# Attention: transposing a tile of scores four slots behind its product instead of five

## What was changed

The lag of the transposes goes from five slots to four, and each of the four groups of products with the values goes one slot to the front. The slots of the copy of `pv`, of the final transposes, of the raw products and of VectorE's work stay.

```diff
-        LAG = 5
+        LAG = 4
 
         def t_tiles(s, t):
             u, i = (s - 1, t - LAG) if t >= LAG else (s - 2, t + NT - LAG)
             return (u, (2 * i, 2 * i + 1)) if unit(u) else (u, ())
 
-        PV_AT = {7: (1, 0), 1: (2, 1), 3: (2, 2), 5: (2, 3)}
+        PV_AT = {6: (1, 0), 0: (2, 1), 2: (2, 2), 4: (2, 3)}
 
         PVS_AT, FIN_AT = 5, 6
```

## The computation

```python
x: (2, 1024, 128); 16 heads of 8; 64 positions to either side
Q, K, V = _heads(x @ Wq.T + bq), _heads(x @ Wk.T + bk), _heads(x @ Wv.T + bv)
scores = einsum('bhqd,bhkd->bhqk', Q, K) * scale
c2p = take_along_axis(einsum('bhqd,shd->bhqs', Q, pos_key) * scale, rel_pos)
p2c = swapaxes(take_along_axis(einsum('bhkd,shd->bhks', K, pos_query) * scale, p2c_pos))
probs = softmax(scores + c2p + p2c, axis=-1)
ctx = einsum('bhqk,bhkd->bhqd', probs, V)
x = layernorm(x + ctx @ Wo.T + bo)
x = layernorm(x + mixture_of_experts(x))       # 8 experts of 256, the best two of each token
```

## Where the time went without the edit

| what | value |
|---|---|
| median of 3 runs | 772.55 us (772.19 to 774.53) |
| profiled execution | 774.44 us, its span 772.6 us |
| TensorE busy | 704.9 us (91%) |
| VectorE busy | 606.5 us (78%) |
| ScalarE busy | 534.8 us (69%) |
| GpSimd busy | 489.4 us (63%) |
| exponentials (L1011, 512 of them) | 278.4 us busy |
| products with the values (L921, 1024 of them) | 136.4 us busy |

### Its profile

The page is one execution under the profiler, slowest core; times in us unless marked ns, Lnnn a source line. Parts: engine busy times, 40 slices in busy tenths (PEclk is TensorE's granted clock), DMA queues, the critical chain, the costliest instruction groups (busy, mean ns, idle before and its releaser), DMA issues. The chain is left out here.

```text
span 772.6 us, 17265 instructions
## 1 busy us (share of the span) xinstructions
PE 704.9 (91%) x5398; PEld 472.9 (61%) x5398; DVE 606.5 (78%) x1527; ACT 534.8 (69%) x972; POOL 489.4 (63%) x752
## 2 busy tenths in 40 slices
PE   5418499999999999999999999999999799999995
PEld 4216366666666666666666666666563578778783
DVE  4754698888888888888898998878889565877666
ACT  4621277777777777777777777777777678867665
POOL 8555585577656776587665689666616357756564
PEclk9859899999999999999999999999999999999999
DMA  7568878787777877887767787777850430033001
GB/s 197 116 200 236 268 217 249 231 260 218 222 229 236 255 222 219 239 260 216 223 203 234 233 241 209 218 224 204 252 143 1 141 134 1 1 112 109 2 0 55
DMA packets 171976, 139.67 MB, mean 181 GB/s; under 512 B 13360, under 2 KB 158320, under 8 KB 171888
## 3 DMA queue, kind: packets, MB, share of 16 engines
q1 hardware_dynamic: 170192, 135.54, 59.7%
q0 software_dynamic: 1120, 2.90, 1.5%
q10 hardware_dynamic: 576, 0.13, 0.1%
HBM read 97.38 MB, written 40.89 MB: 179 GB/s over the span
## 5 line engine op out<-in xcount | busy, mean ns | idle before, releaser
L1011 ACT ACTIVATE probs<-tps 128x512 f32<-128x512 f32 x512 | 278.4, 597 | 118.2 <-PE tps L884 97.1
L1112 DVE TENSOR_REDUCE st<-nat 128x1 f32<-128x640 f32 (+1 forms) x256 | 218.0, 852 | 0.0
L1108 DVE CUSTOM_DVE_ANT_0 near<-nat,skew 128x384 f32<-128x384 f32 (+1 forms) x256 | 133.0, 519 | 78.9 <-PE nat L849 50.4
L801 POOL TENSOR_SCALAR fix<-cmask,raw 128x128 f32<-128x128 f32 x248 | 88.5, 378 | 153.8 <-ACT raw L1033 153.8
L836 PE MATMUL nat<-kst,qst 126*128 126x192 bf16 (+7 forms) x1056 | 155.4, 270 | 10.5 <-DMA pskew<-skew_ring 7.5
L805 POOL TENSOR_TENSOR raw<-raw,fix 128x1024 f32<-128x1024 f32 x62 | 146.8, 2368 | 5.2
L877 PE MATMUL tps<-qst,kst 128*128 128x512 bf16 (+3 forms) x512 | 141.7, 306 | 1.8 <-ACT probs L1011 1.0
L921 PE MATMUL pv<-probs,vst 128*32 128x512 f32 x1024 | 136.4, 605 | 0.8 <-ACT probs L1011 0.8
L884 PE MATMUL tps<-ident,near 128*128 128x128 f32 x704 | 129.9, 274 | 0.0
L1354 POOL TENSOR_TENSOR h_lo<-hf,h_hi 128x512 fp32r<-128x512 f32 x62 | 86.4, 1412 | 58.7 <-ACT hf L1541 58.7
L836 PEld LDWEIGHTS nat<-kst,qst 126*128 126x128 bf16 x1056 | 79.3, 97 | 61.8 <-issue 31.2
(11 more groups left out here) (251 smaller groups left out, 1074.0 us busy)
## 6 DMA issues: line engine op xcount, KB each, us to landing
skew_ring<-raw SPq DMA_DIRECT2D x64, 512.0 KB, 4.0
skew<-skew_ring SPq DMA_DIRECT2D x32, 1024.0 KB, 6.3
pskew<-skew_ring SPq DMA_DIRECT2D x64, 512.0 KB, 6.4
probs<-gates_by_expert SPq DMA_DIRECT2D x4, 1536.0 KB, 9.1
kst<-kparts SPq DMA_DIRECT2D x32, 96.0 KB
skew_ring<-zeros SPq DMA_DIRECT2D x1, 2048.0 KB
kst<-kparts SPq DMA_DIRECT2D x32, 64.0 KB
raw<-in_L_ffn_W SPq DMA_DIRECT2D x2, 1024.0 KB, 10.5
```

The lines of the kernel that those rows point to most:

```text
L801: last = nc.gpsimd.tensor_scalar(fix[:, t, :], mask[:], r[:, kind, t, col:col + 1], 0.0, ALU.mult, ALU.add)
L1011: nc.scalar.activation(probs[:, n, :], tps[n % 2][:], ACT.Exp, scale=SCALE).then_inc(exp_done, 1)
L1108: nc.vector.tensor_tensor_reduce(out=near[u % 2][:, t, x0:x1], in0=nat[t % 2][:, 0:hi - lo], in1=skew[u % 2][:, t, x0:x1], scale=1.0, scal ...
L1112: nc.vector.reduce_max(st[:, t, 1:2], nat[t % 2][:, hi - lo:T], AX_X).then_inc(far_done, 1)
```

## Expected

TensorE was taken to bound the attention stage, busy 100.00 of 100 us. New waits of 0.3 us in 32 units cost 10 us, less 4 us won: 6 us slower, 778.5 us, between 770.5 and 785.

## Timing with the edit

The edit cost 5.5% of the run time.

| what | before | after |
|---|---|---|
| median | 772.66 us (772.19 to 774.53) | 815.19 us (814.32 to 816.73) |
| ratio | | 1.0548, 95% interval 1.0524 to 1.0572 |
| span of the profiled execution | 772.6 us | 813.9 us |
| TensorE busy in 200 to 300 us | 100.00 us | 93.16 us |
| a step in the middle | 15.88 us | 17.0 and 17.8 us in turn |

The kernel is 42.5 us slower. A step is measured here from one transpose of the maxima (L903) to the next. Before, the steps between 100 and 340 us take 15.88 us, all but one; after, they take 17.00 and 17.80 us in turn, so 1.5 us more on average. From the first such transpose to the last, 31 steps, it is 538.9 us instead of 494.8: 44.1 us more, which is the whole loss and a little over, as the stretch ahead of the first one is 1.9 us shorter and the one behind the last 0.9 us.

What follows compares the result with a forecast made beforehand.

Steps and rivals of the forecast that it cites:

- slot 1 was taken as covered: Slots without a product group had a maxima transpose, raw product or final transposes instead; afterwards only slots 5 and 7 lack these.
- The win expected in slot 1: TensorE's weight load waits 0.21 us for an exponential; at most 0.2 us won per unit, likelier 0.1, so 3 us.
- this loss at 0.1 us: Between slots 7 and 0, TensorE was to wait about 0.1 us more.
- VectorE's slack: VectorE's slack of 15 us in 100 should cover the final transposes, which come 1 us later for it.
- The wait for the copy in slot 6: First group, moved from slot 7 to 6, waits 0.2 to 0.5 us for ScalarE's bank copy, made in slot 5.
- The sum: 0.3 us a unit over 32 units costs 10 us, less 4 us won: 6 us slower, 778.5 us.
- The other side: ScalarE keeps pace, its queue emptier; copy lands in time, only winnings remain: 769 us; faster by over 0.3%: 0.14.
- The 1 us expected to be won at the ends of the pipeline: Where the pipeline fills and drains, about 1 us won: one tile less behind the last product of scores.

## Looking back

### Why the prediction was wrong

The prediction said 6 us slower, 778.5 us, between 770.5 and 785; the kernel took 815.2 us against 772.7, 42.5 us slower. The direction was right, the size was not.

**The main cause.** A group of products with the values is 1.0 us of TensorE work. Three of the four groups had covered a piece of another engine's work, and moving them one slot uncovered it. A step of 15.88 us became one of 17.0 or 17.8 us. The groups are called first to fourth, in the order in which a unit's products run; with the second put back into slot 1 the kernel took 798.1 us, with the first alone put back into slot 7 801.1 us, with both 782.0 us. Taken off in the order first, second, rest, the loss is 14 us for the first group (815.2 - 801.1), 19 us for the second (801.1 - 782.0) and 10 us for the rest (782.0 - 772.0); in the other order 17 and 16 us for the second and the first. So most of it is the first and second groups' together, in about equal parts. The rest is all in slot 6 and is put down below to the fourth group's move; that is read from the trace, as neither the third group, nor the fourth, nor the lag was put back alone. The third group's move shows no cost: with the first and second back, slots 2 to 5 took 7.8 us together, as before.

**The step that failed: slot 1 was taken as covered.** The prediction took the wait of 0.21 us in slot 1 as the whole matter there, a win of up to 0.2 us a step, likelier 0.1, and counted only slots 5 and 7 as bare afterwards. It put the second group's leaving slot 1 at nothing, as a transpose of the maxima and a raw product stay there; but these are 0.06 and 0.22 us against 1.0 us. The group had covered what ScalarE does in slot 1 ahead of its exponentials: the copy of the row of maxima (0.27 us) and the issue of its DMA (0.62 us). Bare, this cost TensorE 0.67 us in slot 2 in every step in which VectorE is not late. With the DMA issued behind the exponentials, the wait in slot 2 vanished and the time fell from 815.2 to 804.5 us.

**The win expected in slot 1** was no win but a wait that moved. It stood behind slot 0, which had no group and nothing in its stead (the prediction took every slot without a group to have had one of the smaller pieces). It went, 0.09 us; slot 7 is the bare one now, and behind it, in slot 0, TensorE waits 0.14 us. The prediction had put this loss at 0.1 us: that was right.

**VectorE's slack.** The prediction said that 15 idle us in 100 should cover the final transposes coming 1 us later. This failed too: an average share says nothing of a wait at one place. VectorE waited 1.23 us for them, and in 12 of 32 steps its multiplication then started behind a subtraction of GpSimd's and took 2.0 to 2.4 us instead of 0.24 us. TensorE waited 0.8 us more in such a step and 0.67 us in the next, 14.1 us in all for VectorE in its own rows between 110 and 600 us. With the first group back in slot 7 every multiplication took 0.2 to 0.4 us. With the subtraction cut to one column the long ones went, except two beside another GpSimd addition, but other waits came in their place and the time stayed at 816.0 us; so what the collision costs by itself is not measured. How often it comes was luck: it needs the subtraction to start first, by 0.01 us in six of the twelve steps.

**The wait for the copy in slot 6.** Predicted 0.2 to 0.5 us a step, measured 0.39 us: right. Its reason was only half seen. The prediction put it on the first group's move to slot 6; but with the first and second groups put back, 0.40 us stayed there. The fourth group had left slot 5, so that TensorE reached slot 6's transposes 1.27 us after slot 5's instead of 2.31, and the final transposes want the same copy. With the copy also put ahead of the exponentials, 782.0 fell to 777.6 us, and 0.25 us a step stayed as waits for the exponentials.

**The sum.** It took 0.3 us a unit, though its own terms, 0.2 to 0.5 and another 0.1, give 0.3 to 0.6. That is not what failed it: with the measured 0.39 and 0.14 us, and 0.09 us won, 32 units cost 14 us. By an estimate from the same rows, the 0.67 us that each unit pays, for the DMA issue or for VectorE, are 21 us, and VectorE's further 0.8 us in 12 of them 10 us; these two terms the sum did not have.

**The other side**, that the new order empties ScalarE's queue and only the winnings remain: ScalarE was indeed less busy (67.75 us in 100 instead of 77.02), but because it waited.

**The lag itself.** Alone it was not tried. With the first and second groups back, all slots but slot 6 together took what they had taken before, so the lag shows no cost of its own there. It does leave less time for the row of maxima, wanted one slot earlier. From the transpose of the maxima to the transposes that want the row there were 8.2 us before, and 6.8 us with both groups back, where it was never late. In the changed kernel, with 6.2 us where VectorE is not late, the weight load waited for it 6 times between 110 and 600 us, 2.1 us in all; with its DMA issued behind the exponentials and 5.6 us, TensorE waited up to 1.4 us. The 1 us expected to be won at the ends of the pipeline is there: from the last transpose of the maxima to the end of the last unit it is 21.7 instead of 22.6 us.

### What to carry to other kernels

In an engine's program that is full to the last tenth of a microsecond, long work stands where it covers something: before moving a piece, look at what the other engines do while it runs, at both its old place and the new one, and count their DMA issues too, which no busy share shows. Price the place that is left bare as carefully as the place that is filled, by the length of what stays there. And a mean slack of 15% on a following engine is no slack at the point where its next input comes late: its late work also meets other neighbours than before.

### What the runs showed of the hardware that was not expected

- A VectorE multiplication of two small SBUF tiles took 0.22 or 0.23 us with nothing of GpSimd's beside it, and up to 2.44 us when a GpSimd subtraction of 2.36 us had started 0.01 us ahead of it: it ended 0.08 us behind it. Where both started within 0.004 us, it took 0.22 us and the subtraction 2.45 us. Beside GpSimd's operations with one input tile (0.37 us each) it took 0.22 to 0.43 us.
- Issuing one DMA took 0.62 us of ScalarE's own queue, and the next activation started 0.75 us after the last one ended. It is in no busy time. An activation ahead of the issue in the queue ran beside it: with the issue behind two exponentials, the second ran from 255.26 to 255.85, the issue from 255.17 to 255.82.
- The profile puts such a gap down to TensorE ("0.75 <-PE tps"), although the transposes had ended before, at 311.36 for exponentials that started at 311.81; only ScalarE's queue rows show the issue in between.
